# One Trainium2 core, four mixed blocks: the last batch's expert layer in dense form, four tile buffers, and attention transpositions one pair later

**Profile.** How to read it: one execution, slowest core, us unless ns; L and a number is a source line. 1 busy time by engine, 2 the same in 40 slices (tenths; PEclk the granted TensorE clock), 3 DMA queues, 4 the chain that set the end, 5 groups by cost and what they waited for, 6 DMA issues and landing times.

```text
span 684.4 us, 9759 instructions
## 1 busy us (share of the span) xinstructions
PE 501.1 (73%) x3284; PEld 328.0 (48%) x3284; DVE 359.9 (53%) x711; ACT 228.3 (33%) x610; POOL 247.9 (36%) x258
## 2 busy tenths in 40 slices
PE   2863675877887698799987978998798986565211
PEld 1752244545445465555565645556475553351100
DVE  3999692587687238965643696476226321002000
ACT  1843121333323314363432336334114642303000
POOL 3765442368458512321344314123403220340003
PEclk9976898989999789999999999999799997866555
DMA  7941000034204300012310001121000212201222
GB/s 286 363 160 61 1 0 4 1 113 155 79 22 133 97 2 18 1 56 73 95 32 16 0 10 55 49 73 51 31 1 5 59 47 74 66 15 39 74 82 68
DMA packets 44416, 43.93 MB, mean 64 GB/s; under 512 B 7888, under 2 KB 40528, under 8 KB 43472
## 3 DMA queue, kind: packets, MB, share of 16 engines
q1 hardware_dynamic: 43984, 42.27, 19.3%
q0 software_dynamic: 384, 1.05, 0.5%
HBM read 34.92 MB, written 8.39 MB: 63 GB/s over the span
## 4 chain that ended last, share of the span: by engine, by line
PE 36%; DVE 26%; issue 11%; POOL 9%; SPq 7%; ACT 7%; DMA 2%; POOLq 0%; DVEq 0%; ACTq 0%
PE qc L560 9%; PE qb L560 8%; PE ga L560 6%; PE s L560 5%; SPq L521 4%; PE ua L560 3%; SPq L523 3%; PE tp L563 3%; DVE wk L1147 3%; POOL reg L1458 2%; DVE top L1145 2%; DVE amax L1072 2%; ACT reg L942 2%; POOL wst L1506 2%; DVE reg L1219 2%
## 5 line engine op out<-in xcount | busy, mean ns | idle before, releaser
L1458 POOL TENSOR_TENSOR reg<-reg,rsum 128x512 f32<-128x512 f32 x64 | 68.9, 1096 | 177.0 <-DVE rsum L1233 177.0
L942 ACT ACTIVATE reg<-s,nmax 128x256 f32<-128x256 f32 x128 | 58.9, 476 | 47.2 <-DVE nmax L1226 47.1
L560 PE MATMUL qc<-reg,wM 128*64 128x256 f32 (+1 forms) x384 | 71.1, 409 | 4.5 <-DVE reg L1219 2.8
L560 PE MATMUL qb<-reg,wA_hi 128*128 128x256 f16 x384 | 71.0, 291 | 2.7 <-ACT reg L927 2.7
L563 PE MATMUL tp<-idn,reg 128*128 128x128 f32 x248 | 43.9, 304 | 38.6 <-POOL reg L1458 21.6
L1226 DVE TENSOR_REDUCE nmax<-s 128x2 f32<-128x512 f32 x64 | 40.9, 680 | 34.6 <-PE s L560 34.6
L864 ACT COPY reg<-tp 128x512 f32<-128x512 f32 (+1 forms) x56 | 32.0, 571 | 81.1 <-PE tp L563 81.1
L1219 DVE TENSOR_TENSOR reg<-qb,cosq 128x768 f32<-128x768 f32 x32 | 30.5, 954 | 51.5 <-PE qb L560 51.5
L560 PE MATMUL s<-wtile,moe 128*32 128x256 fp8e4 x640 | 26.2, 317 | 42.0 <-DMA wtile<-wE_d 41.5
L563 PEld LDWEIGHTS tp<-idn,reg 128*128 128x128 f32 x248 | 30.9, 153 | 52.9 <-POOL reg L1458 28.1
L560 PEld LDWEIGHTS qc<-reg,wM 128*64 128x64 f32 (+1 forms) x384 | 38.2, 158 | 34.3 <-issue 22.2
(11 more groups left out here) (191 smaller groups left out, 959.8 us busy)
## 6 DMA issues: line engine op xcount, KB each, us to landing
wtile<-wE_d SPq DMA_DIRECT2D x160, 64.0 KB, 1.7
masks<-in_moe_masks SPq DMA_DIRECT2D x16, 512.0 KB, 3.7
y_d<-masks SPq DMA_DIRECT2D x20, 256.0 KB, 2.3
wM<-in_att_wq SPq DMA_DIRECT2D x1, 2048.0 KB, 8.5
moe<-in_wo_t SPq DMA_DIRECT2D x1, 2048.0 KB, 12.8
wE_d<-wst SPq DMA_DIRECT2D x16, 128.0 KB, 1.9
reg<-in_kc_q SPq DMA_DIRECT2D x1, 1536.0 KB, 11.7
reg<-in_qr_t SPq DMA_DIRECT2D x1, 1536.0 KB, 19.6
```

The lines of the kernel that those rows point to most:

```text
L560: return nc.tensor.matmul(dst, lhsT, rhs, start=start, stop=stop, skip_group_check=not check)
L942: nc.scalar.activation(attn[p % 2][:, k * S:(k + 1) * S], s.tensor[:, (k % 2) * S:(k % 2 + 1) * S], ACT.Exp, bias=nmax[:, o:o + 1], accum_ ...
L1458: nc.gpsimd.tensor_tensor(a, a, rsum[:, o + 2 * hh:o + 2 * hh + 2].unsqueeze(2).to_broadcast([P, 2, S]), ALU.mult).then_inc(attn_ready.sem, 1)
```

**Starting point.**

| what | value |
|---|---|
| median of 3 runs | 685.72 us (678.52 to 688.59) |
| the profiled execution's own time, its span | 686.24 us, 684.4 us |
| TensorE matmuls busy | 501.1 us (73%) |
| VectorE, ScalarE, GpSimd busy | 359.9, 228.3, 247.9 us |
| mean granted clock | 0.873 |
| 0 to 200 us: TensorE busy, granted clock | 137.91 us, 0.89 |
| 200 to 460 us: TensorE busy, granted clock | 223.52 of 260 us, 0.93 and 0.96 |
| 460 to 560 us: TensorE busy, granted clock | 87.78 of 100 us, 0.93 |
| 560 to 610 us: TensorE busy, granted clock | 31.29 of 50 us, 0.79 |
| 610 to 645 us: TensorE busy, granted clock | 14.87 of 35 us, 0.60 |
| 645 to 684 us: TensorE busy, granted clock | 5.69 of 39 us, 0.50 |

**Task.**

```python
x = x + adjacency(ctx, layernorm(x))        # top-k learned adjacency
x = x + ffn_mxfp8(layernorm(x))             # gate, up, silu, down, in blocks of 32
x = x + attention(layernorm(x), ctx)        # 16 heads, 256 x 256 softmax each
x = x + experts(layernorm(x))

def experts(x):                             # E = 32 experts, one per row
    probs = softmax(x @ router_w.T)
    top1_w, top1_idx = max(probs), argmax(probs)
    w_q = clip(round(weight / 0.5), -1, 1) * scale[:, None]
    for e in range(32):
        y = x @ (w_q * expert_masks[e]).T
        out = where(top1_idx == e, y * top1_w, out)
    return out
```

**Change tried.**

- The last batch's expert layer takes another form. Its weights of all 32 experts are loaded as one 2 MB transfer over the feed-forward's gate and up weights once these are used up; its rows, split in a high and a low fp16 part, are multiplied with every expert (16 fills of two banks, 8 matmuls of 512 columns each). ScalarE scales the first 128 rows' products by the routing weight (zero except for the row's own expert) and GpSimd adds them up; VectorE scales and adds those of the other 128 rows.
- The ring of tile weights has four steps in place of two, and SyncE issues all five groups' loads of a batch ahead of its five stores.
- A pair's two attention transpositions go around the next pair's scores (the last pair's into the next batch's beginning), and its context product after the next pair's product with the keys. The context's bank is TP in place of QB, and both transpositions use TP (some used UA).
- The steps of the expert layer beside attention are placed anew, and the gather back of the sorted rows comes after the last pair on GpSimd. Some buffers are moved to make room.

The diff, cut to its core:

```diff
@@ -89,16 +91,28 @@
         steps += [("project_first", b, 0), ("project", b, 0)]
         if more:
             steps += [("adjacency", b + 1)]
-        steps += [("to_keys", b, 0), ("project_first", b, 1), ("project", b, 1)]
+        if b >= 1:
+            steps += [("attn_turn", b - 1, PAIRS - 1, 0)]
+        steps += [("to_keys", b, 0)]
+        if b >= 1:
+            steps += [("attn_turn", b - 1, PAIRS - 1, 1)]
+        steps += [("project_first", b, 1)]
+        if b >= 1:
+            steps += [("context", b - 1, PAIRS - 1)]
+        steps += [("project", b, 1)]
         if b >= 1:
             steps += [("att_out", b - 1)]
         for p in range(PAIRS):
             first, second = BESIDE[min(b, 1)][p] if more else ([], [])
+            if p >= 1:
+                steps += [("attn_turn", b, p - 1, 0)]
             steps += [("scores", b, p)]
             if p >= 1:
-                steps += [("context", b, p - 1)]
+                steps += [("attn_turn", b, p - 1, 1)]
             if p + 1 < PAIRS:
                 steps += [("to_keys", b, p + 1)]
+            if p >= 1:
+                steps += [("context", b, p - 1)]
             if p + 2 < PAIRS:
                 steps += [("project_first", b, p + 2)]
             steps += [(name, b - 1, *args) for name, *args in moe[p][0]]
@@ -108,17 +122,14 @@
                 steps += [("moe_turn", b - 1)]
             steps += [(name, b + 1, *args) for name, *args in first]
             steps += [(name, b - 1, *args) for name, *args in moe[p][1]]
-            steps += [("attn_turn", b, p, 0)]
             if p == 0 and b >= 1:
                 steps += [("logits", b - 1)]
             steps += [(name, b - 1, *args) for name, *args in moe[p][2]]
             steps += [(name, b + 1, *args) for name, *args in second]
             steps += [(name, b - 1, *args) for name, *args in moe[p][3]]
-            steps += [("attn_turn", b, p, 1)]
-        steps += [("context", b, PAIRS - 1)]
-    steps += [("att_out", B - 1), ("moe_turn", B - 1), ("logits", B - 1), ("rank", B - 1), ("tiles", B - 1)]
-    steps += [("gather", B - 1, i) for i in range(GATHERS)]
-    steps += [("group", B - 1, g) for g in range(GROUPS)]
+    steps += [("attn_turn", B - 1, PAIRS - 1, 0), ("attn_turn", B - 1, PAIRS - 1, 1), ("context", B - 1, PAIRS - 1)]
+    steps += [("att_out", B - 1), ("moe_turn", B - 1), ("logits", B - 1)]
+    steps += [("expert", B - 1, f) for f in range(FILLS)]
     return steps
 
 
...
@@ -192,13 +203,16 @@
 MOE = [
     ([], [], [], []),
     ([("rank",)], [], [("tiles",)], []),
-    ([("gather", 0)], [], [("gather", 1)], [("gather", 2)]),
-    ([("gather", 3)], [], [("gather", 4)], [("gather", 5)]),
-    ([("group", 0)], [], [("group", 1)], []),
-    ([("group", 2)], [], [("group", 3)], []),
-    ([("group", 4)], [], [], []),
+    ([], [("gather", 0)], [("gather", 1)], [("gather", 2)]),
+    ([("gather", 3)], [("gather", 4)], [], [("gather", 5)]),
+    ([], [], [], [("group", 0)]),
+    ([("group", 1)], [], [], [("group", 2)]),
+    ([("group", 3)], [], [], [("group", 4)]),
     ([], [], [], []),
 ]
+
+
+FILLS = T * E // EF
 
 
 def moe_beside(b):
...
-    if name == "attn_turn" and args[2] == 1 and args[1] < 4 and args[0] < B - 1:
-        return ["UA"]
     if name == "project_first":
         return []
     if name == "turn_w":
         return [("GA", "UA")[args[1] % 2]]
+    if name == "expert":
+
+        return ("GA", "UA") if args[1] % T == 0 else ("S0", "S1")
     if name == "group":
...
         return [("S0", "S1")[args[1] % 2]]
     return {
         "adjacency": ["GA", "UA"], "adjacency_turn": ["GA"], "ffn_in": ["UA"], "ffn_up": ["GA", "UA"],
         "hidden_turn": ["GA", "UA"], "ffn_down": ["GA"], "keys_turn": ["TP"], "x_turn": ["TP"],
-        "project": ["QB"], "to_keys": ["QC"], "scores": ["S0", "S1"], "attn_turn": ["TP"], "context": ["QB"],
+        "project": ["QB"], "to_keys": ["QC"], "scores": ["S0", "S1"], "attn_turn": ["TP"], "context": ["TP"],
         "att_out": ["QC"], "moe_turn": ["TP"], "logits": ["QC"], "rank": ["QC"], "tiles": ["QC"],
         "gather": ["S0", "S1"],
...
-        wG = sb("wG", C * I)
-        wU = sb("wU", C * I)
+        wGU = sb("wGU", 2 * C * I)
+        wG, wU = wGU[:, 0:C * I], wGU[:, C * I:2 * C * I]
+        wE = wGU[:, :].bitcast(F8)
         wD = sb("wD", (I // P) * D)
-        moe = sb("moe", 4096)
-        wtile = sb("wtile", 2 * 8 * P)
-        wst = sb("wst", 2 * C * EC * D, F8)
+        moe = sb("moe", 3 * NS)
+        wtile = sb("wtile", RING * 8 * P)
+        wst = moe[:, 2048:2560].bitcast(F8)
...
+                if n >= RING:
+                    key = ("group", (n - RING) // GROUPS, (n - RING) % GROUPS)
                     k = bank_of(*key)
                     sp.wait_ge(k.filled, k.done(key))
                 for i in range(8):
                     e = sp.value_load(et[0:1, 8 * g + i:8 * g + i + 1], min_val=0, max_val=E - 1)
-                    o = ((n % 2) * 8 + i) * P
-                    sp.dma_start(wtile[:, o:o + P], wE_d[bass.ds(e, 1)].rearrange("o p x -> p (o x)")).then_inc(ld_w[n % 2].sem, 16)
+                    o = ((n % RING) * 8 + i) * P
+                    sp.dma_start(wtile[:, o:o + P], wE_d[bass.ds(e, 1)].rearrange("o p x -> p (o x)"))\
+                        .then_inc(ld_w[n % RING].sem, 16)
 
             def store_sorted(b, g):
                 k = bank_of("group", b, g)
...
-            for b in range(B):
-                load_tiles(b, 0)
-                for g in range(1, GROUPS):
+            load_a(2)
+            load_b(2)
+            for b in range(B - 1):
+                for g in range(GROUPS):
                     load_tiles(b, g)
-                    if g >= 2:
-                        store_sorted(b, g - 2)
-                store_sorted(b, GROUPS - 2)
-                store_sorted(b, GROUPS - 1)
+                    if g == RING - 1 and b + 3 < B:
+                        load_a(b + 3)
+                        load_b(b + 3)
+                for g in range(GROUPS):
+                    store_sorted(b, g)
+                if b == B - 2:
+                    key = ("ffn_up", B - 1, 3)
+                    for k in both_banks(*key):
+                        sp.wait_ge(k.filled, k.done(key))
+                    sp.dma_start(v3(wE.bitcast(F32), E), wE_d[:, :, :].rearrange("e p x -> p e x")).then_inc(ld_dense.sem, 16)
                 sp.wait_ge(o_ready.sem, o_ready.at(b, 1))
                 sp.dma_start(out[b].rearrange("(t p) d -> p t d", p=P), v3(yt[:, :], T)).then_inc(stored.sem, 16)
-            sp.wait_ge(stored.sem, 16 * B)
+            sp.wait_ge(o_ready.sem, o_ready.at(B - 1, 1))
+            sp.dma_start(out[B - 1, 0:P], acc[:, 0, 0]).then_inc(stored_last.sem, 16)
+            sp.wait_ge(last_step.sem, 3)
+            sp.dma_start(out[B - 1, P:S], acc[:, 1, 0]).then_inc(stored_last.sem, 16)
+            sp.wait_ge(stored_last.sem, 32)
+            sp.wait_ge(stored.sem, 16 * (B - 1))
 
 
         @block.tensor
...
-                pe.wait_ge(QB.drained, QB.free(("context", b, p)))
+                pe.wait_ge(TP.drained, TP.free(("context", b, p)))
                 for hh in range(2):
                     for c in range(T):
-                        last = mm(QB.tensor[DC * hh:DC * (hh + 1), 0:S], kvn[:, c * 2 * DC:c * 2 * DC + DC],
+                        last = mm(TP.tensor[DC * hh:DC * (hh + 1), 0:S], kvn[:, c * 2 * DC:c * 2 * DC + DC],
                                   attT[:, (2 * hh + c) * S:(2 * hh + c + 1) * S], c == 0, c == T - 1)
-                last.then_inc(QB.filled, 1)
+                last.then_inc(TP.filled, 1)
 
             def att_out(b):
-                pe.wait_ge(QB.drained, QB.done(("context", b, PAIRS - 1)))
+                pe.wait_ge(TP.drained, TP.done(("context", b, PAIRS - 1)))
                 pe.wait_ge(QC.drained, QC.free(("att_out", b)))
                 for t in range(T):
...
+            def expert(b, f):
+                q, t = divmod(f, T)
+                if f == 0:
+                    pe.wait_ge(ld_dense.sem, 16)
+                    pe.wait_ge(xsplit_ready.sem, xsplit_ready.at(b, 2))
+                w = wE.rearrange("p (e c o) -> p e c o", e=E, c=C)
+                for half, k in enumerate(both_banks("expert", b, f)):
+                    e = EF * q + 2 * half
+                    pe.wait_ge(k.drained, k.free(("expert", b, f)))
+                    for c in range(C):
+                        for i, src in enumerate((xhi, xlo)):
+                            last = mm(v3(k.tensor[:, :], 2), src[:, c * S + t * P:c * S + (t + 1) * P], w[:, e:e + 2, c, :],
+                                      c == 0 and i == 0, c == C - 1 and i == 1)
+                    last.then_inc(k.filled, 1)
+
             steps = {f.__name__: f for f in (
...
+                drain(TP, ("context", b, p), cT[:, p * S:(p + 1) * S], TP.tensor[:, 0:S])
 
             def moe_turn(b):
                 drain(TP, ("moe_turn", b), x4T, TP.tensor[:, :])
```

(161 more changed lines are left out.)

11 lines of the change are left out of this document (2 added, 9 removed).

**Outcome.** The edit saved 4.3% of the run time.

| | before | after |
|---|---|---|
| median, 4 runs each | 683.14 us | 653.85 us (652.0 to 657.12) |
| ratio of the times, 95% interval | | 0.957 (0.948 to 0.966) |
| span of the profiled run, granted clock | 684.4 us, 0.873 | 650.2 us, 0.920 |
| VectorE's addition of the last attention output to the end | 76.8 us | 44.0 us |
| the same addition of the batch before to this one | 98.6 us | 95.9 us |

A forecast was written before the change was run, and what follows sets the result against it. TensorE or what it waits for was taken to end each of the three changed stretches. From 685.7 us, 30, 11 and 9 were taken off and 2 added back: 637.7, said as 638 us, between 622 and 655.

The forecast's parts named there:

- The dense last batch: Kernel's end after the last logits: 16 fills of 8 matmuls replace routing, gathers and tile groups; 38 us, 30 less.
- A column at the high clock: Dense part's matmuls: 0.42 ns a column, from two matmuls of 432 columns at both clocks; 128 x 512 columns take 27.3 us.
- the clock's rise: Dense part at the kernel's end: 4 us added for TensorE's clock to rise.
- Sums, finish and store: Kernel's end: 2 us for the last sums, 1.5 for the finish and 3.5 for the store.
- GpSimd's additions: Dense part: 15 additions at 1.26 us are 19 us and hide behind TensorE.
- The last attention: Last batch's attention: tiles issued ahead and scores no longer behind the pair before save about 11 us.
- tiles issued ahead without pause leave no wait: Last batch's attention: four ring steps let tiles be issued ahead, against 9.8 us of tile waits; part of the 11 us.
- The batches before: Batches ahead of the last: a pair's delay saves 9 us; border transpositions moved behind normalisation and shared TP cost 2 back.
- hiding half of the waits for GpSimd shortens the batches: Batches ahead of the last: a pair's delay hides half of 17.8 us of TensorE's waits for GpSimd's scaling, 9 us.

**Why the prediction came 16 us too low.**

The forecast was 638 us, from 622 to 655, and the kernel took 653.85: in the range, by one microsecond. Faster was right and its main cause too; two of the three terms of the sum were not, and the range held by little.

The forecast gain was 48 us: 30 from the dense last batch, 11 from the last batch's attention, and 9 less 2 from the batches before. By the medians it was 29.3 (683.14 to 653.85), by the two profiled runs 34.2. The terms below are those of the profiled runs, cut at VectorE's additions of the attention output (of batch 2 and of the last batch), which lie 3.1 us above the median of the kernel before (686.24 us) and 1.9 under that of the changed one (652.0). The forecast also started from 685.72 us, where the median of four is 683.14.

- **The dense last batch (30 us forecast, 33 measured) is the cause of the gain.** With the dense part alone, and the ring, SyncE's order, the attention's order and the places of the expert steps as before, the kernel took 651.39 us beside 682.95. Before, 40 tile loads were issued one by one in the tail while TensorE stood (31.7 us of waits for tiles after 612 us). In the dense form one 2 MB transfer is issued at 586 us, ahead of need, and TensorE works through 128 matmuls without a gap. A column at the high clock costs 0.42 ns, as was read from the gathers: the matmuls start 0.216 us apart. For the clock's rise 4 us were added; it took 1.7 (8 matmuls at 0.43 in place of 0.22 us). Sums, finish and store behind the last matmul took 6.4 us, where 7 were forecast. GpSimd's additions hid behind TensorE as forecast.

- **The last attention (11 us forecast, 2.7 measured): the failed step is that tiles issued ahead without pause leave no wait.** They were issued ahead without pause, and that made another wait: the forecast left out what else stands in SyncE's queue. SyncE issues in order; a batch's 40 loads keep it for 43.9 us, and the change puts all stores behind them. Group 0's store is issued at 573.68 us, ScalarE waits 12.7 us for it with group 2, and TensorE stands 11.1 us at about the place where it stood for tiles before. With two stores put ahead of the last eight loads the kernel took 646.46 us. With each group's eight loads made one transfer of eight fixed experts, so that the rows of the first three batches meet the wrong weights, it took 638.96, and the hole was gone. That this is the forecast's number is chance, as two of its terms were off. The larger ring did what it was for: SyncE's wait for room in this batch fell from 7.5 to 0.2 us, and TensorE's waits for tiles, 9.8 us before, went. SyncE's new order took as much back: with both, and the old order of attention, the last batch took 98.7 us from addition to addition, beside 98.6 before. How the larger ring does with the old order of SyncE was not run.

  The Trainium skill (Perfetto Trace Analysis, What "DMA-bound" means) names such a case, a sequencer whose track is solid DMA slices and whose profiled time is descriptor generation and not data movement. The trace agrees in part: a load is issued every 1.1 us and lands 1.7 us after its issue, but the DMA instruction is 0.33 us of the 1.1, so DMA slices fill 13.3 of the 43.9 us. The rest of the spacing holds SyncE's reading of the index (0.27 us), its work on registers (0.19) and gaps. The Trainium skill also says (DMA: Bandwidth & Descriptors, Anatomy of one DMA — SWDGE (gpsimd) path) that DMA engines do not wait on semaphores and that any semaphore wait happens on the issuing sequencer before dispatch. The trace agrees for SyncE's DMAs: in the changed kernel SyncE itself stood 10.1 us ahead of the last three of these stores until ScalarE had filled their buffers, and the 2 MB load behind them went out only at 586.03 us.

- **The batches before (9 us forecast less 2, -1.3 measured): the failed step is that hiding half of the waits for GpSimd shortens the batches.** The waits for GpSimd's scaling went from 17.8 to 7.8 us, as forecast, but others came in, and more of them: all of TensorE's waits that the profile lists from 80 to 545 us add up to 73.0 us before and 81.4 after. Those for the normalisation at the batches' borders grew from 9.8 to 16.9 us, as the transpositions that had covered them now stand behind; those for ScalarE's copies before the down projection grew from 2.4 to 9.0. From the addition ahead of its first pair to its last pair's row maximum batch 2 took 90.9 us before and 92.2 after. One pair shows why. With the expert layer's ranking in it, the second pair (from its row maximum to the third's) took 12.88 us in both kernels, though TensorE was busy 9.6 us of it before and 6.8 after; VectorE was busy 12.7 us in both (the windows view, before and after):

```profile
395.20:408.08 12.88, 9.61 (x75) 6.21 (x73) 12.71 (x46) 4.06 (x13) 2.04 (x2) 1.00 0.00 1
397.38:410.26 12.88, 6.81 (x51) 4.32 (x49) 12.71 (x46) 3.64 (x12) 2.04 (x2) 0.97 0.01 1
```

TensorE did not end that pair, so work taken from it gave nothing. Where TensorE was busy nearly throughout, the length followed its work, both ways: the fifth pair went from 18.2 to 16.3 us (busy 18.2 and 15.4), the sixth from 14.3 to 15.5 (busy 14.0 and 15.3). The border alone is not the loss either: with its transpositions put ahead of the normalised rows' the kernel took 652.17 us, within the scatter of the changed kernel.

- **The delay as a whole is worth about nothing.** Without SyncE's hole, the kernel took 638.96 us with the later transpositions and 639.93 without; with the hole, 653.85 and 654.81. In the last batch they give 5.6 us (82.4 in place of 88.0, without the hole); ahead of it the run with them was 6.6 us behind. The first border, from batch 0's last row maximum to its addition, took 36.6 to 38.5 us in four traces with them and 33.3 to 35.4 in four without. Part of the difference is the granted clock (0.78 to 0.86, and 0.81 to 0.90), and how it splits stays open.

**What to carry to other kernels.**

More buffers help only if what fills them is free: before giving a ring more room, set the queue's issuing time beside the time the stage has, and ask what else stands in that queue. Here 43.9 us of loads stood beside 45.1 us from the third to the last pair's row maximum (in the run without the hole). Loads that are issued ahead hold up every store behind them, and a double buffer emptied by such a store stops the engine that fills it. A wait taken away from TensorE counts only where TensorE ended the stage; look at whether a stage's length follows its busy time before a wait is booked as a gain.

**What was not expected of the hardware.**

- Eight loads of 64 KB with an indexed source keep SyncE 8.8 us (43.9 us for 40), while the DMA instruction of one load of 512 KB took it 0.58 us and the load landed 5.4 us after its issue (medians): the price was in the issues and not in the bytes. Of the 1.1 us of an indexed load the DMA instruction is 0.33 and the reading of the index 0.27 (SyncE's instructions of the changed kernel: line, operation, count, then least, median and longest ns):

```profile
L549 SPq TENSOR_LOAD <-et x120: 263/268/469, 282.3 to 572.6; - x120
L551 SPq DMA_DIRECT2D wtile<-wE_d x120: 332/333/833, 283.3 to 573.3; - x120
```

- The times of the kernel before spread from 677.74 to 688.59 us, with one at 691.63, and those of the dense part alone from 645.38 to 653.86, with one at 658.83. Profiled runs of the same step order differ mostly where the granted clock does: batch 2 took 123.2 us at 0.96 and 126.6 at 0.92. Differences under some 4 us were therefore read stage by stage, and not from medians.
- VectorE's addition of 128x256 f32 took 0.42 us at 644.80 us, and its next two operations of that size 0.83 us each, while GpSimd worked on the other half. GpSimd also ran during part of the first, and whether it is the reason was not tried.
